# Router's product with standing weights, and two moves in the shared expert's order

**Profile.** How to read it: one execution, slowest core, us unless ns; L and a number is a source line. 1 busy time by engine, 2 the same in 40 slices (tenths; PEclk the granted TensorE clock), 3 DMA queues, 4 the chain that set the end, 5 groups by cost and what they waited for, 6 DMA issues and landing times.

```text
span 1166.7 us, 15507 instructions
## 1 busy us (share of the span) xinstructions
PE 1048.1 (90%) x5833; PEld 764.3 (66%) x5833; DVE 683.8 (59%) x1286; ACT 566.6 (49%) x895; POOL 284.0 (24%) x237
## 2 busy tenths in 40 slices
PE   3899989799999999899999888879999888999894
PEld 2846557788877555589989666658998643444341
DVE  7755767866673568563445387758434662434344
ACT  2374544433344646263423599956332221766562
POOL 6103000045434555544410053320000050000004
PEclk9999999999999999999999989999999799999997
DMA  8996201133233121122227435132320775759935
GB/s 248 242 219 221 102 1 37 37 74 75 40 100 74 2 38 3 2 74 74 74 73 202 115 86 152 22 82 72 141 72 1 298 231 154 246 184 353 376 100 159
DMA packets 97480, 141.65 MB, mean 121 GB/s; under 512 B 47379, under 2 KB 47501, under 8 KB 96783
## 3 DMA queue, kind: packets, MB, share of 16 engines
q1 hardware_dynamic: 38798, 84.03, 21.1%
q0 software_dynamic: 49568, 40.52, 16.1%
q10 hardware_dynamic: 9042, 16.13, 4.4%
HBM read 111.57 MB, written 28.88 MB: 120 GB/s over the span
## 4 chain that ended last, share of the span: by engine, by line
PE 64%; DVE 13%; ACT 13%; issue 5%; DMA 2%; POOL 1%; SPq 1%; ACTq 1%; POOLq 0%; DVEq 0%
PE bank L487 18%; PE bank L758 14%; PE bank L476 5%; PE bank L858 5%; PE bank L555 4%; PE bank L579 3%; PE bank L561 2%; PE bank L872 2%; ACT EXPB L1277 2%; PE bank L785 2%; DMA EWS<-in_L_ffn_expert_w_dram 1%; PE bank L821 1%; ACT TRB L1290 1%; DVE st L1466 1%; DVE YLOW L1488 1%
## 5 line engine op out<-in xcount | busy, mean ns | idle before, releaser
L1038 POOL DMA_INDIRECT pair_table<-ATTRS,idx x80 | 172.4, 2155 | 299.8 <-DMA pair_table<-ATTRS,idx 186.6
L487 PE MATMUL bank<-YHIGH,WHIGH 128*128 128x314 f32 (+1 forms) x576 | 181.2, 315 | 13.0 <-DVE YLOW L1488 5.5
L487 PE MATMUL bank<-YLOW,WHIGH 128*128 128x314 f32 (+1 forms) x576 | 177.8, 309 | 0.0
L487 PE MATMUL bank<-YHIGH,WLOW 128*128 128x314 f32 (+1 forms) x576 | 177.7, 309 | 0.0
L487 PEld LDWEIGHTS bank<-YHIGH,WHIGH 128*128 128x128 f32 x576 | 110.4, 192 | 17.3 <-issue 11.0
L487 PEld LDWEIGHTS bank<-YLOW,WHIGH 128*128 128x128 f32 x576 | 110.3, 191 | 0.2
L487 PEld LDWEIGHTS bank<-YHIGH,WLOW 128*128 128x128 f32 x576 | 110.1, 191 | 0.0
L1314 ACT ACTIVATE ARENA<-bank,COLS 128x314 f32<-128x314 f32 (+1 forms) x96 | 49.7, 523 | 120.3 <-PE bank L487 120.3
L858 PE MATMUL bank<-EWS,ZB 128*64 x288 | 99.8, 490 | 2.1 <-ACT EW1B L1387 1.3
L758 PE MATMUL bank<-WHIGH,HTHIGH 128*125 128x512 f32 x240 | 96.0, 400 | 0.0
L758 PE MATMUL bank<-WLOW,HTHIGH 128*125 128x512 f32 x240 | 95.4, 397 | 0.0
(11 more groups left out here) (339 smaller groups left out, 2204.6 us busy)
## 6 DMA issues: line engine op xcount, KB each, us to landing
EWS<-in_L_ffn_expert_w_dram SPq DMA_DIRECT2D x16, 1536.0 KB, 13.2
W<-in_L_mix_W_dram SPq DMA_DIRECT2D x16, 1024.0 KB, 5.2
EWS<-in_L_ffn_expert_w_dram SPq DMA_DIRECT2D x16, 768.0 KB, 13.9
pair_table<-zero POOLq DMA_DIRECT2D x5, 2441.4 KB, 44.5
ARENA<-pair_table POOLq DMA_DIRECT2D x5, 2187.5 KB, 12.0
W<-in_L_gnn_W_dram SPq DMA_DIRECT2D x8, 1024.0 KB, 5.3
YT<-turn_rows ACTq DMA_DIRECT2D x34, 194.0 KB, 5.9
slot_in<-zero POOLq DMA_DIRECT2D x18, 256.0 KB, 6.8
```

The lines of the kernel that those rows point to most:

```text
L487: ins = pe.matmul(b[:, 0:n], Wp[:, w, k, m * 128:(m + 1) * 128], X[:, k, n0:n0 + n], start=(k == 0 and i == 0), stop=(k == KD - 1 and i == 2))
L1038: pool.indirect_dma_start(out=pair_table[:, :], out_offset=bass.IndirectOffsetOnAxis(ap=idx[:, j:j + 1], axis=0), in_=VC[:, j, :], in_offs ...
```

**Starting point.**

| what | before |
|---|---|
| median of 3 runs | 1166.03 us (1165.9 to 1168.65) |
| profiled execution, own time | 1168.53 us |
| its span in the trace | 1166.7 us |
| mean granted TensorE clock | 0.971 |
| TensorE busy | 1048.1 us (90%) |
| VectorE busy | 683.8 us (59%) |
| ScalarE busy | 566.6 us (49%) |
| GpSimd busy | 284.0 us (24%) |
| chain that ended last, by engine | PE 64%, DVE 13%, ACT 13%, issue 5%, DMA 2% |

**Reference program.**

```python
def ffn(x, gate_w, gate_b, shared_*, expert_*):          # x: 625 x 512, 16 experts, inner width 384
    h = xf @ shared_w1 + shared_b1                       # 512 -> 768, gate and up interleaved
    t = swiglu5(h, shared_act)                           # clip, g * sigmoid(alpha g) * (u + shift)
    z = t @ shared_w2 + shared_b2                        # 384 -> 512
    gate_probs = softmax(xf @ gate_w + gate_b)           # 512 -> 16
    w, idx = top_k(gate_probs, 2);  w = w / sum(w)
    cw = sum(one_hot(idx, 16) * w)
    oe = swiglu5(xf @ expert_w1[e] + expert_b1[e], ...) @ expert_w2[e] + expert_b2[e]
    return sum_e cw[:, e] * oe[e] + z
```

**Patch.** The router's weights become the standing operand: 32 columns of the array for each of four token tiles, which stand side by side (tile_position), with YT moving; the fifth tile follows. Since two neighbouring chunks of 16 columns are loaded at once, the weights are stored with a leading pad of 16 columns, and the lower 16 rows of each result are ignored. ScalarE copies the result to LT, and TensorE transposes it after the first half of tile 0's hidden product; the bank goes from ring RV to ring RA. VectorE adds the bias of that half before it takes the logits. In the shared expert's tiles the bias product stands ahead of the wait for ScalarE's copy, and ScalarE makes tile 0's copy before tile 1's sigmoid. The transposes of the first expert turn's tokens go ahead of the last tile's SW2 products, and ScalarE's copy of them ahead of its wait for that tile's sum.

```diff
@@ -280,7 +280,8 @@
         SB2 = ATTRS[0:P, 768:1280]
         GATEB = FREE[0:P, 2304:2320]
         SACT = FREE[0:P, 2320:2328]
-        GATEW = FREE[:, 2328:2392].rearrange("p (k e) -> p k e", k=KD)
+        GATEW = ATTRS[:, 0:(KD + 1) * NE]
+        LT = TRB[:, 1024:1024 + 2 * P]
 
 
         EWS = nc.alloc_sbuf_tensor_at("EWS", [128, S1 * EW1_WORDS + S2 * EW2_WORDS], F32, offset=offset["QK"] + 4 * 2392)
@@ -771,23 +772,43 @@
             transposes("yf", 0, Z, 2)
             ready(RV, ("yf", 0, 2, 2))
             ready(RA, ("yf", 0, 2, 3))
-            wait(gate_loaded, 16 * 5)
-            b = bank_for(RV, ("gate",))
-            for t in range(T):
+            wait(gate_loaded, 16 * 6)
+            b = bank_for(RA, ("gate",))
+            for tiles in (range(4), range(4, T)):
                 for k in range(KD):
-                    ins = pe.matmul(b[0:P, t * NE:(t + 1) * NE], YT[:, k, t * P:(t + 1) * P], GATEW[:, k, :], start=(k == 0), stop=(k == KD - 1))
-            ins.then_inc(vec_filled, 1)
+                    for t in tiles:
+                        g, n0 = t % 4, P * (t // 4)
+                        ins = pe.matmul(b[32 * g:32 * g + 2 * NE, n0:n0 + P], GATEW[:, k * NE:(k + 2) * NE], YT[:, k, t * P:(t + 1) * P],
+                                        start=(k == 0), stop=(k == KD - 1), tile_position=(0, 32 * g))
+            ins.then_inc(act_filled, 1)
+
+            def turn_tokens(b):
+                s = b % 2
+                pe.wait_ge(xg_loaded[s], 16 * (b // 2 + 1))
+                if b >= 2:
+                    pe.wait_ge(xgt_ready, b - 1)
+                for k in range(KD):
+                    ins = pe.transpose(XT_BANK[s][:, k * 128:(k + 1) * 128], XG[s][:, k * 128:(k + 1) * 128], ident[:, :])
+                ins.then_inc(xt_filled, 1)
+
+            def shared_half(t, half):
+                b = bank_for(RV, ("sh", t, half))
+                for k in range(KD):
+                    ins = pe.matmul(b[0:P, 0:NI], YT[:, k, t * P:(t + 1) * P], SW1[:, k, half * NI:(half + 1) * NI],
+                                    start=(k == 0), stop=(k == KD - 1))
+                ins.then_inc(vec_filled, 1)
 
             def shared_hidden(t):
                 for half in range(2):
-                    b = bank_for(RV, ("sh", t, half))
-                    for k in range(KD):
-                        ins = pe.matmul(b[0:P, 0:NI], YT[:, k, t * P:(t + 1) * P], SW1[:, k, half * NI:(half + 1) * NI],
-                                        start=(k == 0), stop=(k == KD - 1))
-                    ins.then_inc(vec_filled, 1)
+                    shared_half(t, half)
 
             wait(ffn_w_loaded, 16 * 3)
-            shared_hidden(0)
+            shared_half(0, 0)
+            b = bank_for(RV, ("logits",))
+            ready(RA, ("gate",))
+            pe.transpose(b[0:P, 0:128], LT[:, 0:P], ident[:, :])
+            pe.transpose(b[0:P, 128:128 + 2 * NE], LT[0:2 * NE, P:2 * P], ident[0:2 * NE, 0:2 * NE]).then_inc(vec_filled, 1)
+            shared_half(0, 1)
             shared_hidden(1)
             b = bank_for(RA, ("rank",))
             wait(picked_ready, 1)
@@ -813,24 +834,17 @@
                 for k in range(KI):
                     ins = pe.transpose(b[:, k * P:(k + 1) * P], TE[t % 2][0:P, k * 128:(k + 1) * 128], ident[0:P, 0:P])
                 ins.then_inc(act_filled, 1)
-                ready(RA, ("st", t))
                 ready(RA, ("cwt", 1))
                 b = bank_for(RV, ("so", t))
                 pe.matmul(b[0:P, :], CWT[:, t * P:(t + 1) * P], EB2, start=True, stop=False)
+                ready(RA, ("st", t))
+                if t == T - 1:
+                    turn_tokens(0)
                 for k in range(KI):
                     ins = pe.matmul(b[0:P, :], TET[t % 2][:, k * 128:k * 128 + P], SW2[:, k, :], start=False, stop=(k == KI - 1))
                 ins.then_inc(vec_filled, 1)
 
             ready(RV, ("so", T - 1))
-
-            def turn_tokens(b):
-                s = b % 2
-                pe.wait_ge(xg_loaded[s], 16 * (b // 2 + 1))
-                if b >= 2:
-                    pe.wait_ge(xgt_ready, b - 1)
-                for k in range(KD):
-                    ins = pe.transpose(XT_BANK[s][:, k * 128:(k + 1) * 128], XG[s][:, k * 128:(k + 1) * 128], ident[:, :])
-                ins.then_inc(xt_filled, 1)
 
             def turn_hidden(b):
                 pe.wait_ge(te_ready, b + 1)
@@ -874,7 +888,6 @@
                 ins.then_inc(o_filled, 1)
 
             pe.wait_ge(routed, 1)
-            turn_tokens(0)
             for b in range(TURNS + 1):
                 if b < TURNS:
                     hidden(b)
@@ -928,7 +941,9 @@
                     sp.dma_start(XAGAIN[SPLIT:P], x_rows[SPLIT:P]).then_inc(x_again, 16)
 
                     sp.wait_ge(agg_filled, GP)
-                    sp.dma_start(GATEW, A["L0_ffn_gate_w"].rearrange("(k p) n -> p k n", p=128)).then_inc(gate_loaded, 16)
+                    gate_w = A["L0_ffn_gate_w"].rearrange("(k p) n -> p k n", p=128)
+                    sp.dma_start(GATEW[:, NE:].rearrange("p (k e) -> p k e", k=KD), gate_w).then_inc(gate_loaded, 16)
+                    sp.dma_start(GATEW[:, 0:NE], gate_w[:, 0, :]).then_inc(gate_loaded, 16)
                     sp.dma_start(GATEB, A["L0_ffn_gate_b"].partition_broadcast(P)).then_inc(gate_loaded, 16)
                     sp.dma_start(SW2, A["L0_ffn_shared_w2"].rearrange("(k p) n -> p k n", p=128)).then_inc(gate_loaded, 16)
                     sp.dma_start(SB2, A["L0_ffn_shared_b2"].partition_broadcast(P)).then_inc(gate_loaded, 16)
@@ -1340,6 +1355,9 @@
                     high_part(WPER * (L + 1))
             begin_form("yf", 0)
             from_column_form("yf", 0, 2)
+            b = fill_of(("gate",))
+            nc.scalar.copy(LT[:, 0:P], b[:, 0:P])
+            nc.scalar.copy(LT[0:2 * NE, P:2 * P], b[0:2 * NE, P:2 * P]).then_inc(act_drained, 1)
             wait(logits_ready, 1)
             nc.scalar.activation(LOGIT, LOGIT, ACT.Exp).then_inc(gate_exp, 1)
             def load_tokens(b):
@@ -1396,9 +1414,12 @@
                                EW2[:, bass.ds(slot, 1), :, :].rearrange("p s k n -> p s (k n)")).then_inc(ew2b_ready, 1)
 
             for t in range(T):
+                if t == 0:
+                    shared_turned(t)
                 if t + 1 < T:
                     shared_sigmoid(t + 1)
-                shared_turned(t)
+                if t:
+                    shared_turned(t)
                 if t == 1:
                     act.wait_ge(routed, 1)
                     act.wait_ge(mx_ready, 1)
@@ -1410,8 +1431,8 @@
                     act.wait_ge(h_filled, b - 1)
                 nc.scalar.copy(XGT[b % 2], XT_BANK[b % 2][:, :]).then_inc(xgt_ready, 1)
 
+            take_tokens(0)
             act.wait_ge(vec_drained, RV.count(("so", T - 1)))
-            take_tokens(0)
             act.wait_ge(rows_placed, 16)
             load_rows(1)
             load_rows(2)
@@ -1894,11 +1915,21 @@
 
             V.memset(PICKED[:, T, :], 0.0).then_inc(vec_step, 1)
             steps[0] += 1
-            wait(gate_loaded, 16 * 5)
+            wait(gate_loaded, 16 * 6)
             wait(vec_drained, RV.count(("x2", GNN, 3, T - 1)))
             V.tensor_tensor(MX[:, :, :], XN[:, :, :], SB2.unsqueeze(1).to_broadcast([P, T, D]), ALU.add).then_inc(mx_ready, 1)
-            b = fill_of(("gate",))
-            V.tensor_tensor(LOGIT, b[0:P, 0:T * NE].rearrange("p (t e) -> p t e", t=T),
+            def shared_bias(t, half):
+                s = t % 2
+                h = fill_of(("sh", t, half))[0:P, 0:NI].rearrange("p (n c) -> p n c", c=2)
+                bias = SB1[:, half * NI:(half + 1) * NI].rearrange("p (n c) -> p n c", c=2)
+                n0, n1 = half * NI // 2, (half + 1) * NI // 2
+                V.tensor_tensor(GC[s][0:P, n0:n1], h[:, :, 0], bias[:, :, 0], ALU.add)
+                V.tensor_tensor(UC[s][0:P, n0:n1], h[:, :, 1], bias[:, :, 1], ALU.add).then_inc(vec_drained, 1)
+
+            wait(ffn_w_loaded, 16 * 3)
+            shared_bias(0, 0)
+            b = fill_of(("logits",))
+            V.tensor_tensor(LOGIT, b[0:P, 0:T * 2 * NE].rearrange("p (t e) -> p t e", t=T)[:, :, NE:],
                             GATEB.unsqueeze(1).to_broadcast([P, T, NE]), ALU.add).then_inc(vec_drained, 1)
             wait(vec_drained, drained[0])
             then(V.tensor_reduce(LMAX, LOGIT, AX_X, ALU.max))
@@ -1906,12 +1937,8 @@
 
             def shared_gate(t):
                 s = t % 2
-                for half in range(2):
-                    h = fill_of(("sh", t, half))[0:P, 0:NI].rearrange("p (n c) -> p n c", c=2)
-                    bias = SB1[:, half * NI:(half + 1) * NI].rearrange("p (n c) -> p n c", c=2)
-                    n0, n1 = half * NI // 2, (half + 1) * NI // 2
-                    V.tensor_tensor(GC[s][0:P, n0:n1], h[:, :, 0], bias[:, :, 0], ALU.add)
```

(3 more changed lines are left out.)

**Estimate beforehand.** TensorE was taken to set the pace from 914.8 to 1079 us. Gains of 2.1 (router), 5.1 (shared expert) and 0.8 us (expert turns) sum to 8.0, taken as 7.6: 1158.4 us, range 1155 to 1162.3.

**Effect.** New time over old: 0.9899, so faster.

| what | before | after |
|---|---|---|
| median | 1165.97 us (4 runs) | 1155.26 us (1152.42 to 1157.74, 4 runs) |
| ratio after / before | | 0.9899, 95% interval 0.987 to 0.9928 |
| profiled execution, its span | 1168.53 us, 1166.7 us | 1157.74 us, 1155.9 us |
| mean granted TensorE clock | 0.971 | 0.975 |

The kernel became 1.0% faster: 0.0101 of 1166 us is 11.8 us (8.4 to 15.2). The medians themselves lie 10.7 us apart.

A forecast was written before the change was run, and what follows sets the result against it.

The forecast's parts named there:

- The 4.3 us freed are filled with shared-expert work at half speed, so worth about 2.1 us.: Router's stage: time freed by the shorter product goes to shared-expert work at 1.2 GHz until 927.8 us; worth about 2.1 us.
- Four tiles side by side should thus need ... 3.4 us; weight loads may make it 3.8.: Router's product: overlap on different array columns cuts 8.58 us to about 16 steps of 0.21 us, 3.4 us, perhaps 3.8.
- The logits: Router's stage: logits come no sooner, but the ranking product, near 934 us, still follows the shared-expert work; no separate gain.
- The bias product ahead of TensorE's wait for ScalarE's copy in the shared expert's tiles, 5.1 us.: Shared expert: five turns' waits give 2.3 and 2.0 us, the clock 1.7, about 0.9 lost; together 5.1 us.
- the low clock behind the first pause: Shared expert, 946 to 952 us: without the first turn's pause the low clock should mostly go, 1.7 us more.
- the wait of a shared half for VectorE's block tables: Shared expert: the next shared half then waits for VectorE's block tables, losing about 0.9 us again.
- The transposes of the first expert turn's tokens and their copy, moved ahead, 0.8 us.: Expert turns: copy, issue and gaps leave the path, 1.47 us less 0.67 for transposes still on TensorE: 0.8 us.
- The way to slower: Clock stays at 1.2 GHz through 946 us; shared products pay about 9 us, 5.5 return: 1169.5 us; slower overall 0.03.

**Why the prediction was too small in its size, and right in most of its places.**

The main cause of the measured gain is the router's product in its new form, the router's weights standing and the tokens moving: 7.0 of the 12.0 us won up to the first product of the expert turns. With that part alone the kernel took 1160.14 us (0.9889 of before), and its trace reaches the ranking product (the one that ranks the tokens' choices of experts, 21.4 us into this stage before) 7.0 us sooner; with the other moves alone it took 1162.12 us (0.9926), and its trace won 5.0 us behind the ranking product. The split is that of single traces, in which the first part varies by some 0.7 us; the intervals of the two ratios overlap and do not show it.

**The step that failed: "The 4.3 us freed are filled with shared-expert work at half speed, so worth about 2.1 us."** The prediction took the end of the low clock for fixed at 927.8 us, as in the kernel before. It was not. In the new form the granted clock is back at 1.00 2.6 us after the product's start (917.26 us), so all that was freed counts in full, and the shared products that had run at 1.2 GHz run at 2.4. Term by term: the product became 5.42 us shorter (8.58 to 3.16), 32 shared passes 1.94 us shorter (12.65 to 10.71), and the transposes cost 0.33 us; 7.0 together, where 2.1 was forecast. Since the clock was held to be the least certain part, the forecast also took 0.4 us off its sum of 8.0; that went the wrong way.

What decides how soon the clock comes back is what TensorE multiplies there. With 125 columns of tokens standing and 16 moving, the product takes 8.5 us, its records show TensorE busy all through, and the clock stays at 0.50 for all of it and 4.4 to 5.8 us of the wide products behind it, in both kernels that begin the stage with it. With 125 columns moving it is back after 2.6 to 3.9 us, in all five traces of the new form. When the clock had fallen does not tell the two apart: it was 0.7 and 2.7 us ahead of the old product, and 0.6 to 2.9 us ahead of the new one. With the old product put behind two wide shared halves the clock rose in the halves, 4.0 us after they began, and fell again inside the narrow product, 3.4 us after that began. Which trait of the old form does it, the 16 moving columns, the 125 standing ones or the weight loads that fill its time, was not separated.

The Trainium skill's page "TensorE: Matmul & The Clock Gate", in "Part 1: The HAM clock gate", says that "the default state is throttled, and activity releases the throttle", and makes pauses of TensorE what brings the clock down. The first half agrees with the trace: the clock was low when the stage began, behind a pause of 2.8 us and a few transposes, and rose with work. On the second the trace differs: with the old product behind the wide halves, the fall at 921.7 us came with TensorE, by its records, busy in 3.33 of 3.33 us ahead of it. Here the measurement decides.

**"Four tiles side by side should thus need ... 3.4 us; weight loads may make it 3.8."** The router's product measured 3.16 and, in a second run of the same kernel, 3.51 us: the number is right, but partly by luck. It counted passes of 0.21 us as before, and 40 of them brought down to 16 steps by the overlap. With the loops exchanged, so that neighbours use the same columns, the product took 4.64 us and not 8.4: 0.12 us for each pass. So the steps are shorter than was counted and the overlap saves less, a factor of 1.3 to 1.5 and not of 2.5. Most of the gain is the narrow standing operand; standing side by side adds 1.1 to 1.5 us. On that remainder the Trainium skill's "TensorEngine Tiling (Array Packing)", "Key Properties", says that different tiles can load and multiply in parallel; the trace agrees as far as 4.64 against 3.16 us goes.

**The logits.** They were forecast to come no sooner. VectorE took them at 921.21 us instead of 923.46, since the product was shorter and the half ahead of them ran at full clock. They were not the limit either way: the ranking product waited for TensorE alone, at 929.0 us where 934 had been forecast.

**The bias product ahead of TensorE's wait for ScalarE's copy in the shared expert's tiles, 5.1 us.** Measured 4.9 behind the ranking product in the changed kernel, and 5.0 with the moves alone. The wait for ScalarE, 4.3 us before, is gone from the list of waits, the low clock behind the first pause is gone (the six passes of the first tile's products with the shared expert's second weights took 2.8 us instead of 4.5), and the wait of a shared half for VectorE's block tables was 1.0 us where 0.9 was forecast. This step held. The low clock is tied to the pause by the trace with the moves undone and the new router's product kept: there the pause of 2.0 us is back, and these six passes take 4.3 us again.

**The transposes of the first expert turn's tokens and their copy, moved ahead, 0.8 us.** Worth nothing: with only that move put back, the way from the ranking product to the first expert product took 42.29 us against 42.30. The prediction counted the copy and the gaps as gone. But 1.13 us of issue stands between the shared expert's last sum and the first expert product once they are, where before 0.13 us stood behind the copy. The code has a register load of the slot number there; that it is the cause was not tried.

**The way to slower** was a clock that stays low longer behind a shorter product. The opposite happened.

The rest, 1.4 us given back behind the first expert product, is not explained; traces of kernels with the same code there differ by up to 2 us.

**What to carry to other kernels.**

Which operand stands can decide more than the time of one small product: here a product that loads 125 columns of weights to move 16 kept TensorE occupied by its records and still left its clock low, and the wide work behind it paid too. Turn it so that the long side moves, and read the granted clock for some microseconds behind a narrow product before pricing what its removal is worth. When forecasting, do not hold a low spell of the clock fixed in time if the work inside it is what the change replaces.

**What the runs showed of the hardware that was not expected.**

- The granted clock fell from 1.00 to 0.50 at 921.7 us, 3.4 us into a product with 125 standing and 16 moving columns, after TensorE had been busy by its records without a pause for 10.8 us; and it stayed low over 5.2 us of products with 384 moving columns behind it (one trace).
- The router's 20 products with 32 standing columns, four in a row on the same columns of the array, took 4.64 us, and interleaved over four groups of columns 3.16 to 3.51 us, all mostly at 1.2 GHz; with 125 standing and 16 moving columns they took 8.55 us at 1.2 GHz. At first at 2.4 and then at 1.2 GHz, that last form took 4.92 us.
- With a copy and its hand-over taken out from in front of the first expert product, 1.10 to 1.13 us of issue stood there (five traces), where 0.13 us had stood behind the copy (three traces).
